# One counted semaphore of VectorE split into nine, and a block register shared

## The diff under test

VectorE's counted semaphore `prep` becomes nine, each counting one a chunk, so that most waits of a chunk share the value t + 1. The increments that nobody waits for go. The register with a window's block of nodes is loaded at the head of a chunk's body and kept for the next chunk, instead of being loaded in `add_window` and again in `add_extras`; the first chunk of a turn loads two. The arithmetic and its order on each engine stay. The change's own description counts 235 VectorE instructions in a turn of the loop after it.

```diff
@@ semaphores
-        PREP = 12
...
-        prep, er_seen = sem("prep"), sem("er_seen")
+        er_seen, lin_ready, e_ready, scanned = sem("er_seen"), sem("lin_ready"), sem("e_ready"), sem("scanned")
+        carried, reach_ready, reached, seg_ready = sem("carried"), sem("reach_ready"), sem("reached"), sem("seg_ready")
+        arg_ready, weighted = sem("arg_ready"), sem("weighted")
@@ main_vector: front, across
-                def after(t, n):
-                    dve.wait_ge(prep, PREP * t + n)
...
-                                      er[:, u].rearrange("p c h -> p h c"), ALU.add).then_inc(prep, 2)
-                    after(t, 2)
-                    dve.scalar_tensor_tensor(e[:], lin[:], SLOPE, lin[:], ALU.mult, ALU.max).then_inc(prep, 1)
-                    after(t, 3)
+                                      er[:, u].rearrange("p c h -> p h c"), ALU.add).then_inc(lin_ready, 1)
+                    dve.wait_ge(lin_ready, t + 1)
+                    dve.scalar_tensor_tensor(e[:], lin[:], SLOPE, lin[:], ALU.mult, ALU.max).then_inc(e_ready, 1)
+                    dve.wait_ge(e_ready, t + 1)
...
-                                           op0=ALU.add, op1=ALU.max).then_inc(prep, 1)
-                    after(t, 4)
-                    dve.tensor_tensor(seg_max[:], max_f[:], max_b[:], ALU.max).then_inc(prep, 1)
+                                           op0=ALU.add, op1=ALU.max).then_inc(scanned, 1)
+                    dve.wait_ge(scanned, t + 1)
+                    dve.tensor_tensor(seg_max[:], max_f[:], max_b[:], ALU.max)
...
@@ numerators: after(t, 7), (t, 8), (t, 9) become waits for t + 1 on reach_ready, reached, seg_ready;
@@ the increments of prep go to reach_ready, reached, seg_ready, arg_ready, weighted, and the one on decay goes
-                def add_window(t, u):
-
-                    b = of_window(BLOCK_OF, t + 1, NODE_TILES - 1)
+                block_of = {}
+
+                def add_window(t, b, u):
+
                     dve.wait_ge(moved_psum, t + 2)
...
-                def add_extras(t, u):
+                def add_extras(t, b, u):
...
                         before = of_window(EXTRAS_TO, t, NODE_TILES)
-                        b = of_window(BLOCK_OF, t + 1, NODE_TILES - 1)
...
                 def body(t, i, u, phase, more):
                     k = i * 2 + u - 1
+                    if u == 0:
+                        block_of[-1] = of_window(BLOCK_OF, t, NODE_TILES - 1)
+                    block_of[u] = of_window(BLOCK_OF, t + 1, NODE_TILES - 1)
...
-                    add_window(t - 1, (u - 1) % SLOTS)
-                    add_extras(t, u)
+                    add_window(t - 1, block_of[u - 1], (u - 1) % SLOTS)
+                    add_extras(t, block_of[u], u)
@@ main_scalar, main_tensor: the waits on other engines, alike
-                    act.wait_ge(prep, PREP * t + 10)
+                    act.wait_ge(arg_ready, t + 1)
...
-                    pe.wait_ge(prep, PREP * t + 4)
+                    pe.wait_ge(scanned, t + 1)
...
-                    pe.wait_ge(prep, PREP * t + PREP)
+                    pe.wait_ge(weighted, t + 1)
```

More of the change, by code:

```diff
@@ L832, in across @@
                                            data1=psum[0:HEADS, TAILS, P:2 * P][:, ::-1],
-                                           initial=-BIG, op0=ALU.add, op1=ALU.max).then_inc(prep, 1)
+                                           initial=-BIG, op0=ALU.add, op1=ALU.max).then_inc(carried, 1)
                 def numerators(t, u, beside=lambda: None):
@@ L843, in numerators @@
                     beside()
[L845 to L850, removed]
+                    dve.tensor_copy(carry_f[:, (u + 1) % SLOTS, 0:1], carry_f[:, u, P:P + 1]).then_inc(reach_ready, 1)
+                    dve.wait_ge(reach_ready, t + 1)
+                    dve.tensor_tensor(reach_f[:], reach_f[:], reach_b[:], ALU.max).then_inc(reached, 1)
+                    dve.wait_ge(reached, t + 1)
+                    dve.tensor_tensor(seg_max[:], seg_max[:], reach_f[:], ALU.max).then_inc(seg_ready, 1)
+                    dve.wait_ge(seg_ready, t + 1)
                     dve.tensor_tensor(arg[:, 0:CE], e[:], seg_max[:], ALU.subtract)
-                    dve.tensor_tensor(arg[:, CE:], from_prev[:], hc(seg_max)[:, :, 0], ALU.subtract).then_inc(prep, 1)
+                    dve.tensor_tensor(arg[:, CE:], from_prev[:], hc(seg_max)[:, :, 0], ALU.subtract).then_inc(arg_ready, 1)
                     dve.wait_ge(exp_ready, t + 1)
                     ex = ex_of(u)
-                    dve.tensor_scalar(decay[:, u], ex[0:1, CE:], -1.0, None, ALU.add).then_inc(prep, 1)
+                    dve.tensor_scalar(decay[:, u], ex[0:1, CE:], -1.0, None, ALU.add)
                     row4 = rows[:, u].rearrange("p c (h d) -> p c h d", d=HEAD_COLS)
                     dve.tensor_tensor(row4, row4, hc(ex).rearrange("p h c -> p c h").unsqueeze(3).to_broadcast(
-                        [P, CHUNK_COLS, HEADS, HEAD_COLS]), ALU.mult).then_inc(prep, 1)
+                        [P, CHUNK_COLS, HEADS, HEAD_COLS]), ALU.mult).then_inc(weighted, 1)
                 def of_window(which, n, most):
@@ L987, in main_vector @@
                 schedule((dve, mixed_body, between))
-                add_window(CHUNKS - 1, SLOTS - 1)
+                add_window(CHUNKS - 1, block_of[SLOTS - 1], SLOTS - 1)
             def main_scalar(act):
@@ L1015, in exponentials @@
                 def exponentials(t, u):
-                    act.wait_ge(prep, PREP * t + 2)
+                    act.wait_ge(lin_ready, t + 1)
                     act.sem_inc(masks_free, 1)
                     nc.scalar.copy(rows[:, u, :, HEAD_DIM::HEAD_COLS], ones_row[:].rearrange("p (c h) -> p c h", h=HEADS))
-                    act.wait_ge(prep, PREP * t + 10)
+                    act.wait_ge(arg_ready, t + 1)
                     nc.scalar.activation(ex_of(u), arg[:], ACT.Exp).then_inc(exp_ready, 1)
@@ L1100, in carries @@
                 def carries(t, u):
-                    pe.wait_ge(prep, PREP * t + 6)
+                    pe.wait_ge(carried, t + 1)
                     nc.tensor.matmul(psum[:, SMALL, 0:HEADS], carry_f[:, u, 0:P], ident[0:HEADS, 0:HEADS], start=True, stop=True)
```

## The computation

```python
def _L0_gnn_ref(...):                       # 3750 nodes, 120000 edges sorted by dst, 8 relations, 4 heads of 64
    feat_all = jnp.einsum('ni,rhid->rnhd', inputs, conv_weights)
    feat_src_e = feat_all[edge_type, edge_src]
    ...
    e = jax.nn.leaky_relu(el + er, negative_slope=LEAKY_SLOPE)
    m = jax.ops.segment_max(e, edge_dst, num_segments=N_NODES)
    ex = jnp.exp(e - m[edge_dst])
    denom = jax.ops.segment_sum(ex, edge_dst, num_segments=N_NODES)
    alpha = ex / denom[edge_dst]
    h = jax.ops.segment_sum(alpha[..., None] * feat_src_e, edge_dst, num_segments=N_NODES)
    return h.reshape(N_NODES, OUT_FEAT) + h_bias

def _L0_mix_ref(x, w_qkv, w_out, b_out):    # linear attention, 8 heads of 64
    ...
    dots = jnp.einsum('bhnd,bhne->bhde', k, v)
    out = jnp.einsum('bhnd,bhde->bhne', q, dots) * (1.0 / n)
    return out.transpose(...).reshape(...) @ w_out + b_out

xn = _layernorm(x, axis=-1)
x = x + _L0_gnn_ref(xn, ...) + _L0_mix_ref(xn[None], ...)[0]
x = x + _L0_ffn_ref(_layernorm(x, axis=-1)[None], ...)[0]   # on the top half of the nodes by a score
return x
```

## The kernel as it stood

| | |
|---|---|
| median of 3 runs | 1818.41 us |
| the profiled execution's own time | 1823.28 us |
| its span | 1821.2 us |
| PE busy | 1399.8 us (77%) |
| DVE (VectorE) busy | 1152.8 us (63%) |
| POOL (GpSimd) busy | 1034.7 us (57%) |
| ACT busy | 502.9 us (28%) |
| mean granted TensorE clock | 0.859 |

### One profiled run, no edit

The page is one execution under the profiler, slowest core; times in us unless marked ns, Lnnn a source line. Parts: engine busy times, 40 slices in busy tenths (PEclk is TensorE's granted clock), DMA queues, the critical chain, the costliest instruction groups (busy, mean ns, idle before and its releaser), DMA issues. The chain is left out here.

```text
span 1821.2 us, 21629 instructions
## 1 busy us (share of the span) xinstructions
PE 1399.8 (77%) x5656; PEld 995.7 (55%) x5657; DVE 1152.8 (63%) x2651; ACT 502.9 (28%) x1265; POOL 1034.7 (57%) x1085
## 2 busy tenths in 40 slices
PE   6999990678786877788678878786987878814897
PEld 4887880445554545455455545554655655604675
DVE  8556999666656666666675566656565656687311
ACT  2743440223222232323232223223121221121321
POOL 3443005576667666766776676667577777400751
PEclk9999995788888987888787888888999889956999
DMA  9965765343334333433433343334244444110320
GB/s 357 418 246 208 276 242 183 79 110 92 96 96 108 99 96 96 107 92 94 107 97 93 95 108 97 97 96 107 78 109 108 107 109 107 48 52 0 86 67 19
DMA packets 82089, 222.35 MB, mean 122 GB/s; under 512 B 34310, under 2 KB 41626, under 8 KB 76210
## 3 DMA queue, kind: packets, MB, share of 16 engines
q0 software_dynamic: 50240, 134.39, 27.3%
q1 hardware_dynamic: 27122, 52.76, 8.5%
q10 hardware_dynamic: 4608, 34.08, 4.6%
HBM read 165.03 MB, written 56.14 MB: 121 GB/s over the span
## 5 line engine op out<-in xcount | busy, mean ns | idle before, releaser
L760 POOL DMA_INDIRECT rows_mem<-features,feat_idx x945 | 896.1, 948 | 518.4 <-issue 282.7
L1120 PE MATMUL psum<-rows_mem,work 128*128 128x260 f32 x1890 | 606.3, 451 | 191.0 <-DVE rows_mem L858 189.1
L1120 PEld LDWEIGHTS psum<-rows_mem,work 128*128 128x128 f32 x1890 | 378.7, 217 | 311.0 <-DVE rows_mem L858 221.1
L858 DVE TENSOR_TENSOR rows_mem<-rows_mem,psum 128x3900 f32<-128x3900 f32 x63 | 264.2, 4194 | 0.0
L613 PE MATMUL psum<-rows_mem 128*128 128x260 f32 x960 | 223.8, 389 | 6.7 <-ACT rows_mem L515 6.2
L613 PEld LDWEIGHTS psum<-rows_mem 128*128 128x128 f32 x960 | 181.3, 193 | 33.8 <-ACT rows_mem L515 6.7
L1013 ACT COPY work<-psum 4x256 f32<-4x256 f32 x63 | 22.8, 362 | 598.8 <-PE psum L1088 598.8
L867 DVE SCALAR_TENSOR_TENSOR work<-psum,block_base,dst_f 128x1920 f32<-128x1920 f32 x63 | 139.6, 2218 | 70.0 <-issue 68.8
L1191 PE MATMUL psum<-work,misc 128*128 128x512 f32 x240 | 115.5, 604 | 0.0
L829 DVE TENSOR_TENSOR_SCAN work<-work,psum 4x128 f32<-4x128 f32 x63 | 29.5, 468 | 126.4 <-PE psum L1097 126.4
L813 DVE TENSOR_TENSOR lin<-rows_mem,er 128x60 f32<-128x60 f32 x63 | 16.5, 263 | 143.7 <-issue 138.6
(11 more groups left out here) (280 smaller groups left out, 1980.0 us busy)
## 6 DMA issues: line engine op xcount, KB each, us to landing
features<-rows_mem ACTq DMA_DIRECT2D x30, 1040.0 KB, 5.5
heads_of_runs<-work SPq DMA_DIRECT2D x1, 15120.0 KB, 73.6
work<-heads_of_runs SPq DMA_DIRECT2D x9, 1680.0 KB, 8.9
rows_mem<-features,feat_idx POOLq DMA_INDIRECT x945, 2.8
x_res<-in_x SPq DMA_DIRECT2D x1, 3072.0 KB, 13.5
out<-x_res SPq DMA_DIRECT2D x2, 1280.0 KB
acc<-in_edges SPq DMA_DIRECT2D x1, 2362.5 KB, 50.4
rows_mem<-in_conv ACTq DMA_DIRECT2D x2, 1040.0 KB, 7.7
```

Source lines behind the costliest of these rows:

```text
L760: pool.indirect_dma_start(out=rows[0:real, u, c], out_offset=None, in_=features, in_offset=bass.IndirectOffsetOnAxis(ap=feat_idx[0:real, n ...
L858: dve.tensor_tensor(row4, row4, hc(ex).rearrange("p h c -> p c h").unsqueeze(3).to_broadcast([P, CHUNK_COLS, HEADS, HEAD_COLS]), ALU.mult) ...
L1120: last = nc.tensor.matmul(psum[:, SUMS + u, 0:ROW], onehot[:, u, c], rows[:, u, c], start=(c == 0), stop=(c == CHUNK_COLS - 1))
```

## Forecast, written ahead of the run

The key/value loop was taken as bound by a ring of VectorE, TensorE and GpSimd; ending the back-jump stall saves 2.71 us of wait plus 2 to 3 of slow products, about 5 us a turn, 75 in 15 turns: 1743 us, range 1723 to 1821.

## Measured

Faster: a run takes 2.8% less time than it did.

The changed kernel takes 1766.92 us (median of four runs, 1765.96 to 1768.53) against 1818.8 us (median of four): a ratio of 0.9715, 95% interval 0.9698 to 0.9732. It is 2.85% faster.

The account below looks back on a forecast made before the run.

Parts of the forecast that it names:

- the stall: At the key/value loop's turn end, VectorE idles 6.00 us with no releaser, read as instructions arriving late after the back jump.
- the case without the stall: Key/value loop: the back jump stops stalling, saving about 5 us a turn, 75 in 15 turns: 1743 us; 6 in 10.
- the one with it (about 1815): Key/value loop: the back jump still stalls and little moves, about 1815 us.
- the register work beside the stall: Other register work and loads in VectorE's turn hide behind busy engines, so removing them moves little.
- The wait: At the key/value loop's turn end, TensorE waits 2.71 us for VectorE's late work; saved each turn if the stall goes.
- The clock: After that wait TensorE runs at the low clock, four products in 2.10 us against 1.14; perhaps 2 to 3 us saved.
- The count: The key/value loop's saving of about 5 us was counted for 15 turns, 75 us in all.
- 235 instructions: The length of VectorE's turn that the forecast expected after the change took out registers and loads.
- the fast four products: TensorE's four products at the key/value loop's turn end: 1.14 us when fast, against 2.10 at the low clock.
- GpSimd's 56.2: GpSimd's own gathers in a key/value turn, 56.2 us of the 63.3 shown; about 6.5 us at most to be won.
- The rival to the slower side: Key/value loop: stall stays, two block loads ahead add a tenth of 6.00 us a turn, 9 in all: 1827 us; slower 0.12.

## Review

### Why the prediction was right

**The main cause is the length of VectorE's turn in the key/value loop.** Before, the turn was 264 instructions long. At each jump back to the loop's head VectorE stood still for 5.6 to 6.3 us while instructions were fetched again: the instruction queue moved 70 packets in 13 turns, and moves 5 now, and at the turn's end shown before it starts the first two within 1 us of VectorE's last addition (which ends at 955.05 us). With 242 instructions no such fetch follows the jump, VectorE idles 0.9 us, and a turn takes 58.0 us where it took 62.0. The proof is a run that put 22 instructions into branches that are never taken: it executes what the changed kernel executes, its turn is 264 long again, the packets are back at 100 where the changed kernel has 29, and it took 1830.7 us against 1766.9.

**The forecast read the stall rightly.** It named 1743 us as the likeliest time, with a range of 1723 to 1821 that holds the 1766.9. I had taken the 6.00 us of idle time at the turn's end, with no engine to blame and the gather already landed, for instructions that arrive late, and gave 6 in 10 that the shorter turn would end it. It did. The kernel's own mix loop was the sign: its turn was 257 instructions, it showed no such stall, and the instruction queue moved 5 packets in it before and after. That the range holds the time says little by itself: it is wide enough to hold both the case without the stall and the one with it (about 1815). What was right is the cause; of the 75 us forecast, 51.9 came.

**What else the change saves is worth nothing that shows.** The forecast said that the register work beside the stall hides behind busy engines. With the semaphores alone a turn took 58.01 us, with both halves 58.02; with the register alone it took 56.92, and 57.98 when the loop started 8 us later (the last section is on that). Either half brings the turn under the limit, and the second half then adds nothing.

**The size was too large, in each of its terms.** The forecast was 5 us a turn, 75 us in all: 2.71 us of TensorE's wait for VectorE's late work at the turn's start, and 2 to 3 us from products no longer run at the low clock, in 15 turns. Measured over 13 turns were 62.01 - 58.02 = 4.0 us a turn.

- The wait: the one for the late work, 31.9 us in the 13 turns, went whole, but TensorE's waits for VectorE's scaled rows grew from 143.0 to 150.4 us. The waits gave 1.9 us a turn, not 2.7.
- The clock: TensorE's busy time fell from 630.2 to 603.9 us, 2.0 us a turn, the low end of the forecast. Before, products ran at half speed in three places of a turn: behind two waits of 5 to 6 us for the scaled rows, and behind the stall. The forecast priced the third alone, and it is gone; but behind the other two the slow stretch is longer now, 6.4 to 6.9 us in every turn where it was 4.0 to 6.1. The granted clock of the 13 turns rose only from 0.83 to 0.85 (of 2.4 GHz; its two levels are 2.4 and 1.2).
- The count: a loop of 15 turns jumps back 14 times, and the stretch from the last jump to the mix loop became longer, 73.5 us where it was 69.3; the cause stays open.

Together 52.2 us in this loop, where 75 were forecast.

Three smaller readings of the forecast were off, and nothing hangs on them: 235 instructions are the mix loop's turn and 242 the key/value loop's; the fast four products took 1.15 us, not 1.14; and 63.3 us a turn less GpSimd's 56.2 leave 7.1 us to win at most, not 6.5.

**The rival to the slower side had its mechanism right.** I had said that if the stall stays, the block loads ahead of the turn's first operation lengthen it, by 0.6 us a turn. In the run with 22 never-executed instructions the stall stays and the kernel took 13 us more than the one before, 0.9 us for each of 14 jumps (in the profiled executions its loop took 6 us more). That the loads are the whole of it is argued, not shown. In the changed kernel those loads show as 0.90 us of VectorE's idle time, and cost nothing: with the nine semaphores alone, where no block is loaded there, the idle time is gone and a turn takes 58.01 us against 58.02.

**Where the rest of the possible gain is.** GpSimd's gathers, 15 a chunk, are the floor: 56.2 us a turn by their time before. GpSimd waited 38.8 us for TensorE's sums in 400 us of the kernel before, and 9.7 us in as long a stretch now, 1.4 us a wait, one a turn. The run with the block register alone shows what is left: its turns take 56.9 us, with one turn in three at 55.5, in which TensorE returned to the high clock earlier.

The Trainium skill (Runtime: NRT & Kernel Launch, Instruction fetch mechanics) has instructions come in blocks of 256, two of them held, and a taken branch that leaves them stall. The trace agrees that a jump back can stall for a fetch. The first two packets start within 1 us of it. Where the limit lies is known for this loop alone: turns of 256, 257 (the mix loop's before) and 260 instructions ran without the stall, also when the one of 256 lay 63 instructions later, and 264 did not. In the compiled program, with the labels of branch targets left out, the longest turn without the stall is 254 instructions and the shortest with it 258, so the limit encloses one of that page's blocks and not two. Why it lies there stays open: both kernels that stall have the long turn at the same place in the program, and no run moved it, so a limit of the place, for a turn of that length, is not excluded.

### What to carry to other kernels

Idle time of an engine once a turn, just behind the loop's last instruction, with no releaser and with packets on the instruction queue, was here a jump back that fetches. Look for packets that start where the idle time starts, compare the packets of a whole profile with the number of turns, and count the engine's instructions in a turn, those in never-taken branches included. Taking out the few that stood above the limit was worth a whole stall a turn (6 us of VectorE, 4 us of the kernel), however cheap they were to execute; what was taken out below the limit was worth nothing by that route. Two loads moved to the head of a turn cost, as far as these runs tell, 0.9 us a turn where a stall stood ahead of them and other engines waited, and nothing where they did not, so see whether anything waits there.

### What was not expected of the hardware

The same turn, instruction for instruction, took 56.9 us or 58.0 us as the loop began earlier or later: with the block register alone the kernel took 1751.6 us, and with the loop started about 8 us later, by increments put ahead of it, 1777.2 us; some 17 of the 26 us between them are more than the late start. The difference goes with TensorE's clock. After an idle time of 5 to 6 us its products ran at the low level for 3.6 us in some turns and up to 7 in others, in a pattern of three turns, in the one, and for 6 to 7 us in all turns in the other. That the clock makes all of it is not shown: the granted clock of 13 turns was 0.87 and 0.85 in these two, but 0.87 also with the nine semaphores alone, whose turns took 58.0 us. So two kernels that differ by 1% on such a loop may differ in nothing but when, and where in the program, it starts; here the half of the change that looked 15 us better than the whole is not better by what it executes.
